# Three wide products of a constant ahead of each piece's map products, in a chunked delta-rule scan

## What was changed

A constant tile `wide` of 128x512 ones is added. In `map_products`, for the first half of each piece, behind the waits and in front of the first map product, TensorE multiplies the 128x128 identity with `wide` into the first bank of `psM` three times, in fp32, with `start=True` and `stop=True`. The map products that follow begin with `start=True` and overwrite the bank. It happens once in each of 128 pieces (turns 2 to 17).

```diff
@@ chunks
     eye = sb("eye", [P, 2 * HD])
+    BURST = 3
+    wide = sb("wide", [P, 512])
     scur = sb("scur", [P, 2, 2 * HD])
@@ gpsimd setup
-            for t in (lmask, qmask, cmask):
+            for t in (lmask, qmask, cmask, wide):
                 link(pool.memset(t[:], 1.0))
@@ map_products
                             pe.wait_ge(m_read, jo * 2 + half + 1 + 1)
                             settle(pe, passed_pe)
+                            if half == 0:
+                                for _ in range(BURST):
+                                    nc.tensor.matmul(psM[:, 0:512], ident[:], wide[:], start=True, stop=True)
                             for h, (r, side) in enumerate(zip(heads, sides)):
```

## The program it belongs to

```python
def step(S, inp):
    qt, kt, vt, at, gft = inp
    bs1 = einsum('bhk,bhkv->bhv', kt, S)
    S1 = S + at[..., :, None] * bs1[..., None, :]
    S2 = exp(gft)[..., None] * S1
    bs2 = einsum('bhk,bhkv->bhv', kt, S2)
    S3 = S2 + at[..., :, None] * bs2[..., None, :] + kt[..., :, None] * vt[..., None, :]
    o = einsum('bhk,bhkv->bhv', qt, S3)
    return (S3, o)
...
out3 = stack([z, z, o], axis=2).reshape(B, 3 * N, H, HD)
out = out3[:, -N:]            # outputs are wanted for the last third of the 3N rows only
return (layernorm(out * gate) * ln_w) @ Wout
```

## Baseline

| | before |
|---|---|
| time, median of 3 (us) | 4512.14 (4510.33 to 4530.65) |
| the profiled execution: its own time / its span (us) | 4510.08 / 4508.4 |
| PE busy / weight load | 3675.8 us (82%) / 2640.4 us (59%) |
| DVE, ACT, POOL busy | 2478.2 us (55%), 1930.4 us (43%), 643.1 us (14%) |
| mean granted TensorE clock | 0.744 of full speed |
| state copies of turns 2 to 10 at | 1388.2, 1563.3, 1738.2, 1913.1, 2087.8, 2262.9, 2438.2, 2619.6, 2804.9 us |
| state copies of turns 11 to 18 at | 2976.5, 3148.7, 3316.3, 3487.6, 3660.3, 3821.1, 3999.0, 4161.5 us |

### Its profile

One profiled execution on the slowest core, in us unless ns is written; L12 is line 12 of the kernel. 1 busy time (PEld: TensorE's weight loads), 2 busy tenths in 40 slices (PEclk: granted clock), 3 DMA queues, 4 the chain that ended last, 5 costly groups with the idle time before them and its releaser, 6 DMA issues. The chain is left out here.

```text
span 4508.4 us, 221725 instructions
## 1 busy us (share of the span) xinstructions
PE 3675.8 (82%) x96612; PEld 2640.4 (59%) x96612; DVE 2478.2 (55%) x4413; ACT 1930.4 (43%) x4724; POOL 643.1 (14%) x321
## 2 busy tenths in 40 slices
PE   5999399998329998999899999888888888877454
PEld 2444144443327777787777877766776767665222
DVE  3555334343596575575575675876876867100333
ACT  3666255554214434334434434544454544333342
POOL 3666345464100000000000000000000000000000
PEclk9999699998555555555555555989998988676677
DMA  2333323232434443344444444554554654222221
GB/s 73 114 114 120 116 76 121 88 114 97 154 109 146 141 159 135 133 159 146 141 152 138 161 149 148 181 174 157 190 179 155 195 165 151 76 76 59 87 83 40
DMA packets 341603, 583.18 MB, mean 129 GB/s; under 512 B 96612, under 2 KB 182544, under 8 KB 341329
## 3 DMA queue, kind: packets, MB, share of 16 engines
q1 hardware_dynamic: 338261, 574.66, 38.4%
q10 hardware_dynamic: 3068, 5.59, 0.3%
HBM read 278.86 MB, written 267.74 MB: 121 GB/s over the span
## 5 line engine op out<-in xcount | busy, mean ns | idle before, releaser
L1188 PE MATMUL c_psP<-c_scur,c_mb 64*32 64x32 f32 (+1 forms) x24832 | 935.0, 216 | 239.3 <-ACT c_scur L927 158.2
L927 ACT ACTIVATE c_scur<-c_psP 128x64 f32<-128x64 f32 x2047 | 453.5, 222 | 1306.2 <-PE c_psP L1188 1292.1
L1188 PEld LDWEIGHTS c_psP<-c_scur,c_mb 64*32 64x32 f32 (+1 forms) x24832 | 680.5, 121 | 381.8 <-issue 277.8
L1208 PE MATMUL c_psD<-c_lqx,c_rr 32*32 32x32 f32 (+1 forms) x16384 | 513.2, 233 | 194.9 <-DVEq L1095 166.9
L1241 PEld LDWEIGHTS c_psM<-c_ysb,c_ld 32*64 32x64 f32 x16384 | 478.6, 185 | 132.1 <-issue 71.7
L1208 PEld LDWEIGHTS c_psD<-c_lqx,c_rr 32*32 32x32 f32 x16384 | 392.5, 131 | 250.2 <-issue 207.3
L1241 PE MATMUL c_psM<-c_ysb,c_ld 32*64 32x32 f32 (+1 forms) x16384 | 523.7, 265 | 0.3 <-issue 0.3
L1208 PE MATMUL c_psC<-c_lqx,c_r 32*32 32x16 f32 (+1 forms) x16384 | 471.3, 203 | 1.4 <-issue 1.4
L769 DVE TENSOR_TENSOR c_tmp<-c_tl 128x120 f32<-128x120 f32 (+14 forms) x480 | 408.1, 850 | 56.2 <-DVE c_rec L1114 42.2
L907 POOL COPY c_save<-c_save 128x64 f32<-128x64 f32 x34 | 12.6, 369 | 2980.8 <-ACTq L934 2978.0
L1208 PEld LDWEIGHTS c_psC<-c_lqx,c_r 32*32 32x32 f32 x16384 | 422.9, 137 | 1.9 <-issue 1.5
(11 more groups left out here) (284 smaller groups left out, 5789.3 us busy)
## 6 DMA issues: line engine op xcount, KB each, us to landing
lv_scr<-c_lv SPq DMA_DIRECT2D x128, 512.0 KB, 5.6
c_ld<-lv_scr SPq DMA_DIRECT2D x128, 512.0 KB
rec_scr<-c_rec SPq DMA_DIRECT2D x128, 384.0 KB, 3.0
c_rc<-rec_scr SPq DMA_DIRECT2D x128, 384.0 KB, 3.6
c_src<-src_scr SPq DMA_DIRECT2D x64, 656.0 KB, 6.1
c_src<-src_scr SPq DMA_DIRECT2D x64, 528.0 KB, 5.9
c_tt<-c_ttr SPq DMA_DIRECT2D x128, 256.0 KB, 2.7
gq_scr<-c_gq SPq DMA_DIRECT2D x64, 384.0 KB, 6.3
```

The costliest lines, as they stand in the source:

```text
L927: act.activation(scur[:, (k + 1) % 2], psP[:, 0:2 * HD], ACT.Copy).then_inc(s_done, 1)
L1188: last = nc.tensor.matmul(psP[side.start:side.start + w, y:y + HD], mb[side, k, h // 2, m0:m0 + w], scur[side, k % 2, h // 2 * HD:(h // 2 ...
L1208: last = nc.tensor.matmul(ps[r, o:o + n], rr[k][r, u], lqx[r, u, x:x + n], start=True, stop=True)
```

## Timing with the edit

Run time went up by 3.8%.

The kernel became slower: 4690.49 us (4678.85 to 4702.07) against 4515.39 us, a ratio of 1.0385 with a 95% interval of 1.0353 to 1.0418, or some 175 us. The profiled execution was the slowest of its four and spans 4700.3 us, 191.9 us more than the one of before, so the numbers read from the two traces add up to some 192 us and not to 175.

What follows compares the result with a forecast made beforehand. TensorE's in-order stream was taken to bound the chunk phase; +20 us in turns 2 to 9, +85 in turns 10 to 15 and -15 in the last 16 pieces summed to +90 us, giving 4600 us, between 4430 and 4750 us.

Steps and rivals of the forecast that it cites:

- The path: Chunk phase: TensorE's in-order stream bounds it, and nothing hides the three wide products between state steps.
- The mechanism of the return: Turns 2 to 9: the burst raises the clock, thin products lose it before the next; 70% of a piece at high level.
- the three terms of the sum: Expected time changes: turns 2 to 9 +20 us, turns 10 to 15 +85 us, last 16 pieces -15 us.
- the price of a burst in turns 2 to 9: Turns 2 to 9: a burst takes 3.6 us, between 2.8 us at 2.4 GHz and about 5.5 us at 1.2 GHz.
- The return: Turns 2 to 9: without its burst, a piece falls from 19.7 us to about 16.4 us through the higher clock.
- the last 16 pieces: Last two turns: the pieces win about what they pay for bursts, -15 us in all.
- turns 10 to 15: These 48 pieces: little clock to win, a burst costs 2.8 us less about 1, +85 us in all.
- the "about 1" for dips that go away: Turns 10 to 15: about 1 us per piece comes back because dips of the clock go away.
- The other side: Turns 2 to 9: clock holds through whole pieces, 16.5 us each, 205 us won; kernel about 4420 us; faster 0.32.

## Review

### Why the prediction had the direction right and the size half

The chunk phase works in turns of 8 pieces: turns 2 to 9 without query rows, turns 10 to 15 with them, and the last two turns without chunk products. A burst is the three wide products at the middle of a piece; the thin products are the phase's own, on 32 or 64 rows of the array. A granted clock of 0.50 is TensorE's lower level, 1.00 its higher one.

The main cause: 128 bursts hold TensorE for 517 us in the row of state steps, where no state step goes on meanwhile, and the clock that they raise gives only about 325 us back. Of the 192 us by which the profiled kernel grew, 49 arose in turns 2 to 9, 110 in turns 10 to 15, where the clock was up already, and 31 in the last two turns. With the bursts in turns 2 to 9 alone the kernel took 4552.69 us (some 39 more than before), with those of turns 10 to 17 alone 4649.45 us (136 more); the two add up to the measured 175.

- *The path.* The prediction said that TensorE's in-order stream bounds the phase and that nothing hides a burst. That held: products of the same 512 columns on a 32x32 corner of the array, with which the clock of turns 2 to 9 stayed at 0.53, lengthened these turns by 335.8 us for 338.7 us of products.
- *The mechanism of the return.* It said that the burst raises the clock in turns 2 to 9 and that it is lost over the thin products before the next one. So it was: 0.50 before the burst, 1.00 behind it for about half a piece, 0.76 on average against 0.54. The Trainium skill, "TensorE: Matmul & The Clock Gate", section "What's actually happening", says that the lower clock is the default and that activity of the engine releases it; the 2 us stretches with 0.50 ahead of the burst and 1.00 behind it agree, but TensorE was busy for 93.89 of 100 us of thin products in the kernel before and stayed at 0.50. Its section "A second HAM failure mode: psum-queue depth-cycling" tells of a kernel in which frequent short idle times between groups of products made the clock swing. Here the fall lies behind idle times of 0.61 and 0.18 us at the start of a piece; no run separates these from the thinness of the products, and in turn 11 an idle time of 0.71 us left the clock at 1.00. Why it falls stays open.
- *The steps that failed* are the sizes of the three terms of the sum. It was 20 + 85 - 15 = 90 us; the traces show 48.6 + 109.9 + 31.5 = 190 us. All three came out dearer, by 29, 25 and 46 us.
- *First: the price of a burst in turns 2 to 9.* It was put at 3.6 us, as if 70% of the burst ran at the higher level, like the piece around it. But a burst comes when the clock is down, and runs down there until the clock rises near its end: 4.70 us. That is 70 us more over 64 bursts. The return was put too low as well, at 3.3 us per piece where 3.9 came. (By the prediction's own counts, 656 records against 784 in 18.7 us, a piece at full clock takes 15.6 us and not 15, and the return would be 2.9.) So these turns lost 48.6 us and not 20.
- *Second, and the largest: the last 16 pieces.* They were to win about what they pay and more, -15 us. They lost 31.5: 4.40 us a burst, and only 2.3 back. The clock was at its higher level for about a third of these turns already: it rose from 0.68 to 0.78, where it rose from 0.54 to 0.76 in turns 2 to 9. By these clocks and the lengths of the turns I estimate that a burst took some 9 us out of the lower level in turns 2 to 9 and under 4 us here. The waits for ScalarE's copy of the state are the same at both levels (0.41 us ahead of a step of 0.43 or of 0.64 us, lines below), and a higher clock shortens no such wait; but no run shows that they made the return smaller, and by the estimate a microsecond taken out of the lower level gave no less back here than in turns 2 to 9.
- *Third: turns 10 to 15.* The price of 2.8 us was near (3.04), the "about 1" for dips that go away came to 0.75: 109.9 us against 85.
- *The other side.* The clock held through whole pieces was the condition for a faster kernel, and it did not hold. How fast an early piece would be with the clock up throughout, and whether VectorE would set its pace, no run shows. (This case took off 110 us for the later turns, where the sum has 85 - 15 = 70.)

Lines that show the steps of the last two turns in the kernel before, at both levels of the clock:

```profile
4046.77 0.43 PE L1188 MATMUL c_psP<-c_scur,c_mb 64*32 64x32 f32 x16 [0.41 <-ACT c_scur L927]
...
4054.94 0.64 PE L1188 MATMUL c_psP<-c_scur,c_mb 64*32 64x32 f32 x16 [0.41 <-ACT c_scur L927]
```

### What to carry to other kernels

Work added to raise a clock is paid at the low clock, for it runs before the rise: price it there (4.70 us a burst here, not the 2.81 us at full clock), and set against it only the time until the clock falls again. Look stretch by stretch: where the clock is already up (0.92 here), such work is mostly loss, 110 of the 192 us; and where it is up for part of the time (0.68 here), there is less to give back, 2.3 us for a price of 4.40.

### What the runs showed of the hardware

With three products of 512 columns on a 32x32 part of the array in each piece (5.29 us without a gap) the granted clock of turns 2 to 9 stood at 0.53; with the same three on the whole array it was 0.76. In turns 10 to 15 the clock was 0.84 with the corner products, 0.92 with none and 0.95 with the whole-array ones. And one whole-array product was followed by the higher clock behind some bursts and not behind others of the same turn (0.62 on average in turns 2 to 9). Thin products alone went with both levels: 0.50 throughout 100 us of turns 4 and 5 of the kernel before, in which TensorE was busy for 93.89 us, but 0.91 in turn 11 and 0.70 in turn 17, with no wide product in any of them.
